# Attention and mixture of experts: q and k scaled by pair of heads, with another order of prologue and tail

## What was changed

It does five things. VectorE scales q and k by the root of the mean square no longer tile by tile (`scale_chunk`, 8 heads of 128 tokens) but by pair of heads over all 512 tokens (`scale_pair`), two pairs ahead of their use. The lists of pieces are ordered anew: three projections go from the prologue to the first iteration, ScalarE and VectorE split Wq after x, and GpSimd makes the four ALiBi row patterns instead of VectorE. The five weighings `wbc` 3 to 7 of the first sequence and its down products move to other places in the tail. Gate and up of the second sequence have a fifth PSUM bank in the tail. The comparison of experts overwrites the part below the diagonal with eight smaller comparisons instead of a full one, a product with a triangle and a maximum.

```diff
-PROLOGUE = [("xT", 0)] + [("qk0", i) for i in range(8)] + [("gl", 0)] + [("v0", i) for i in range(4)]
-PROLOGUE += [("qk1", 0), ("qk1", 1), ("tk", 0), ("tq", 0), ("al", 0), ("qk1", 2)]
+PROLOGUE = [("xT", 0)] + [("qk0", i) for i in range(7)] + [("gl", 0), ("qk0", 7), ("tk", 0), ("v0", 0), ("v0", 1), ("tq", 0)]
+PROLOGUE += [("v0", 2), ("v0", 3), ("al", 0)]
...
 FIRST_SLOTS = [
-    [("tq", 1), ("tk", 1), ("qk1", 3), ("qk1", 4)],
-    [("tq", 2), ("tk", 2), ("qk1", 5), ("ty", 0), ("qk1", 6), ("qk1", 7)],
-    [("tq", 3), ("tk", 3), ("v1", 0), ("ty", 1), ("v1", 1), ("v1", 2), ("v1", 3), ("xT", 0)],
-    [("tq", 4), ("tk", 4), ("qk0", 0), ("ty", 2), ("al", 1), ("qk0", 1), ("qk0", 2)],
-    [("tq", 5), ("tk", 5), ("qk0", 3), ("ty", 3), ("qk0", 4)],
-    [("tq", 6), ("tk", 6), ("qk0", 5), ("ty", 4), ("qk0", 6), ("qk0", 7), ("gl", 0)],
-    [("tq", 7), ("tk", 7), ("v0", 0), ("ty", 5), ("v0", 1)],
-    [("tq", 0), ("tk", 0), ("v0", 2), ("ty", 6), ("v0", 3), ("al", 0)],
+    [("qk1", 0), ("tq", 1), ("tk", 1), ("qk1", 1), ("qk1", 2)],
+    [("qk1", 0), ("tq", 1), ("tk", 1), ("qk1", 1), ("qk1", 2)],
+    [("tq", 2), ("tk", 2), ("qk1", 3), ("ty", 0), ("qk1", 4), ("qk1", 5)],
+    [("tq", 2), ("tk", 2), ("qk1", 3), ("ty", 0), ("qk1", 4), ("qk1", 5)],
+    [("tq", 3), ("tk", 3), ("qk1", 6), ("ty", 1), ("qk1", 7), ("v1", 0)],
...
+    [("tq", 5), ("tk", 5), ("qk0", 0), ("ty", 3), ("qk0", 1), ("qk0", 2)],
+    [("tq", 6), ("tk", 6), ("qk0", 3), ("ty", 4), ("qk0", 4), ("qk0", 5)],
+    [("tq", 7), ("tk", 7), ("qk0", 6), ("ty", 5), ("qk0", 7), ("gl", 0), ("v0", 0)],
+    [("tq", 0), ("tk", 0), ("v0", 1), ("ty", 6), ("v0", 2), ("v0", 3), ("al", 0)],
 ]
 SECOND_SLOTS = [
-    [("tq", 1), ("tk", 1), ("qk1", 0), ("ty", 7), ("qk1", 1), ("qk1", 2), ("qk1", 3)],
-    [("tq", 2), ("tk", 2), ("qk1", 4), ("proj", 0), ("qk1", 5), ("ty", 0), ("qk1", 6), ("qk1", 7)],
...
+    [("tq", 1), ("tk", 1), ("qk1", 0), ("ty", 7), ("qk1", 1), ("qk1", 2)],
+    [("tq", 2), ("tk", 2), ("qk1", 3), ("proj", 0), ("ty", 0), ("qk1", 4), ("qk1", 5)],
+    [("tq", 3), ("tk", 3), ("qk1", 6), ("ty", 1), ("qk1", 7), ("v1", 0), ("v1", 1)],
+    [("xnT", 0), ("tq", 4), ("tk", 4), ("route", 0), ("ty", 2), ("al", 1), ("v1", 2), ("v1", 3), ("gate", 0), ("up", 0)],
     [("tq", 5), ("tk", 5), ("gate", 1), ("up", 1), ("ty", 3), ("gate", 2), ("up", 2)],
...
-    [("wbc", 0), ("wbc", 1), ("wbc", 2), ("ty", 6)] + [("wbc", i) for i in range(3, 8)],
+    [("ty", 6), ("wbc", 0), ("wbc", 1), ("wbc", 2)],
 ]
...
+ALL_PIECES += [(1, "wbc", i) for i in range(3, 8)]
...
+EARLIER_DOWN = (3, 6)
...
+        LATE_BANKS = [ps_s[0][0], ps_s[0][1], ps_w[(RING_END - 2) % RING], ps_w[(RING_END - 1) % RING], ps_s[1][0]]
...
+            def alibi_row_pattern(m):
+
+                pool.tensor_scalar(alQ[:, m, :], rows_f[:, :], row_coef[:, m:m + 1], row_coef[:, NT + m:NT + m + 1],
+                                   ALU.mult, ALU.add).then_inc(al_rows_ready, 1)
...
+                pool.wait_ge(rows_in, 32)
+                for m in range(PAIRS // 2):
+                    alibi_row_pattern(m)
...
                         act.activation(xT_hi[:, :], bank(t, kind)[:, :], ACT.Copy).then_inc(xT_hi_ready, 1)
+                        split_w("q", 0)
                         act.wait_ge(xT_lo_ready, 1)
                         act.activation(xT[:, :], bank(t, kind)[:, :], ACT.Copy).then_inc(xT_copied, 1)
+                        omega_softplus()
...
                 if kind == "pv":
                     pv(t, off, i)
                 elif kind == "tq":
-                    tiles_ = [nth(t, off, N_QK, i // 4 * N_QK // 2 + NT + n) for n in range(NT)]
-                    turn_pair(w, q_tok, i, tiles_ if i % 4 == 0 else ()).then_inc(q_turned, 1)
+                    pe.wait_ge(q_scaled, nth(t, off, PAIRS, i))
+                    turn_pair(w, q_tok, i).then_inc(q_turned, 1)
                 elif kind == "tk":
-                    tiles_ = [nth(t, off, N_QK, i // 4 * N_QK // 2 + n) for n in range(NT)]
-                    turn_pair(w, k_tok, i, tiles_ if i % 4 == 0 else ()).then_inc(k_turned, 1)
+                    pe.wait_ge(k_scaled, nth(t, off, PAIRS, i))
+                    turn_pair(w, k_tok, i).then_inc(k_turned, 1)
...
-                    if (kind, i) == ("qk0", 1):
+                    if (kind, i) == ("xT", 0):
                         turn_u()
-                    if (kind, i) in (("qk0", 3), ("qk0", 5)):
-                        gate_weights((i - 3) // 2)
+                    if (kind, i) in (("qk0", 3), ("qk0", 4)):
...
                 LAST = HD // P - 1
-                earlier_down(0)
                 pe.wait_ge(exp_ready, nth(B - 1, 0, N_S, N_S - 3))
                 late_project(0, range(LAST))
                 piece(B, "pv", H - 2)
                 piece(B, "pv", H - 1)
+                piece(1, "wbc", 3)
+                piece(1, "wbc", 4)
                 late_project(1, range(LAST))
                 pe.wait_ge(exp_ready, nth(B - 1, 0, N_S, N_S - 1))
                 turn_y(B, -1, PAIRS - 1, LATE_TURN_BANKS[0])
+                piece(1, "wbc", 5)
+                piece(1, "wbc", 6)
                 late_project(0, [LAST])
                 late_project(1, [LAST]).then_inc(late_proj, 1)
+                piece(1, "wbc", 7)
+                pe.wait_ge(wbc_used, nth(B - 1, -1, NB - 1, NB - 2))
                 for m in range(HALF, NT):
                     last = late_project(m, range(LAST + 1))
                 last.then_inc(late_proj, 1)
+                earlier_down(0)
+                late_turn(0)
                 earlier_down(1)
-                late_turn(0)
...
@@ -1195,8 +1205,12 @@
                     late_gate_up("up", 0, i)
                     if i == LATE_TURN:
                         late_turn(1)
-                        earlier_down(3).then_inc(down_ready, 1)
+                    if i == LATE_TURN + 1:
                         late_scores(1)
+                    if i in EARLIER_DOWN:
+                        last = earlier_down(2 + EARLIER_DOWN.index(i))
+                        if i == EARLIER_DOWN[-1]:
+                            last.then_inc(down_ready, 1)
...
-            def scale_chunk(t, off, g, i):
-
-                n = g * N_QK // 2 + i
-                dve.wait_ge(rms_ready, nth(t, off, 4, 2 * g + 1 - is_k(i)))
-                dve.wait_ge(qk_copied, nth(t, off, N_QK, n))
-                chunk = (k_tok if is_k(i) else q_tok)[:, tile_of(i), g * HG:(g + 1) * HG, 0:D]
-                dve.tensor_tensor(chunk, chunk, rms[:, g, tile_of(i), is_k(i), :].unsqueeze(2).to_broadcast([P, HG, D]),
-                                  ALU.mult).then_inc(qk_ready, 1)
+            def scale_pair(t, off, m, is_q):
+
+                g = m // (PAIRS // 2)
+                dve.wait_ge(rms_ready, nth(t, off, 4, 2 * g + is_q))
+                dve.wait_ge(qk_copied, nth(t, off, N_QK, g * N_QK // 2 + is_q * NT + NT - 1))
+                heads = slice(2 * m, 2 * m + 2)
+                tokens = (q_tok if is_q else k_tok)[:, :, heads, 0:D]
+                in_group = slice(2 * m - g * HG, 2 * m - g * HG + 2)
+                dve.tensor_tensor(tokens, tokens, rms[:, g, :, 1 - is_q, in_group].unsqueeze(3).to_broadcast([P, NT, 2, D]),
+                                  ALU.mult).then_inc(q_scaled if is_q else k_scaled, 1)
...
-                dve.tensor_tensor(r_ea[:, :, :, :], other, own, ALU.is_gt)
...
+                chain(dve.tensor_tensor(r_ea[:, :, :, :], other, own, ALU.is_gt))
+
+            def route_experts(t, off, chain):
 
                 r_ea, r_eb = compared(t)
-                chain(dve.tensor_tensor(r_eb[:, :, :, :], other, own, ALU.is_ge))
-                chain(dve.tensor_tensor(r_eb[:, :, :, :], r_eb[:, :, :, :],
-                                        ones_tri[:, :, :].unsqueeze(1).to_broadcast([P, NT, E, E]), ALU.mult))
-                chain(dve.tensor_tensor(r_ea[:, :, :, :], r_ea[:, :, :, :], r_eb[:, :, :, :], ALU.max))
+                e2 = r_bi[:, :].rearrange("p (n e) -> p n e", e=E)
+                whole = r_ea[:, :, :, :]
+
+                def below(first, later, at, steps):
+
+                    out = bass.AP(whole.tensor, whole.offset + at, [list(whole.ap[0]), [E * E, NT], *steps])
+                    return dve.tensor_tensor(out, first, later, ALU.is_ge)
+
+                n = E
+                while n > 2:
+                    half = n // 2
+                    for c in range(0, E, n):
+                        last = below(e2[:, :, c:c + half].unsqueeze(2).to_broadcast([P, NT, half, half]),
+                                     e2[:, :, c + half:c + n].unsqueeze(3).to_broadcast([P, NT, half, half]),
+                                     (c + half) * E + c, [[E, half], [1, half]])
+                    n = half
+                twos = e2.rearrange("p n (c s) -> p n c s", s=2)
+                last = below(twos[:, :, :, 0], twos[:, :, :, 1], E, [[2 * E + 2, E // 2]])
+                chain(last)
...
+                unit_u()
```

(133 more changed lines are left out.)

15 lines of the change are left out of this document (removed), and 3 rows, old and new, of tables (FIRST_SLOTS, SECOND_SLOTS).

## The computation

```python
# per sequence: T = 512, C = 128, H = 16 heads of D = 64; E = 16 experts in G = 4 groups, K = 4, TG = 2
def attn(x):
    q, k, v = (x @ W for W in (Wq, Wk, Wv))                  # (T, H, D) each
    q, k = rmsnorm(q) * q_rms_w, rmsnorm(k) * k_rms_w        # over D
    gate = softplus(einsum('thd,hd->ht', k, u / |u|) / sqrt(D))
    bias = -max(i - j, 0) * (softplus(omega) * slopes)[h] * gate[h, j]
    y = softmax(q @ k.T / sqrt(D) + bias, causal) @ v
    return y @ Wproj

def ffn(x):
    scores = sigmoid(x @ router_weight.T); sc = scores + e_bias
    group_scores = sum of the 2 largest sc of each group
    masked = where(group among the TG best, sc, 0)
    tidx = top_k(masked, K)                                   # ties: the lower index
    tw = scores[tidx] / sum * 2.5
    routed = sum over the chosen experts of tw * (silu(x @ g_e) * (x @ u_e)) @ d_e
    return routed + the shared expert's mlp(x)

x = x + layernorm(attn(layernorm(x)))
x = x + layernorm(ffn(layernorm(x)))
```

## Where the time went without the edit

| | |
|---|---|
| time, median of 3 runs | 278.28 us (278.22 to 279.71) |
| the profiled execution | 278.59 us, span 276.8 us on the slowest core (core 4) |
| spans of the 8 cores | 272.6 to 276.8 us |
| TensorE (PE) busy | 238.4 us, 86% of the span |
| VectorE (DVE) busy | 182.6 us, 66% |
| ScalarE (ACT) busy | 142.0 us, 51% |
| GpSimd (POOL) busy | 49.1 us, 18% |
| the three matmuls of one projection piece | 484, 419 and 419 ns |
| a scaling of one tile of q or k (`L1390`, 128x512) | 697 ns, 32 of them |
| an ALiBi row pattern on VectorE (`L1292`) | 1.2 us on the chain for the third of four |
| tail, `L1513`, `L1514`, `L1516`: the comparison's steps | 1.22, 1.64 and 0.68 us |
| first matmul of a projection, first of the scores, last stage | 12.3, 37.2 and from about 216 us |

### Profiler output for the unedited kernel

How to read it: one execution, slowest core, us unless ns; L and a number is a source line. 1 busy time by engine, 2 the same in 40 slices (tenths; PEclk the granted TensorE clock), 3 DMA queues, 4 the chain that set the end, 5 groups by cost and what they waited for, 6 DMA issues and landing times.

```text
span 276.8 us, 6643 instructions; the slowest of 8 cores (272.6 to 276.8 us)
## 1 busy us (share of the span) xinstructions
PE 238.4 (86%) x2675; PEld 195.6 (71%) x2675; DVE 182.6 (66%) x488; ACT 142.0 (51%) x309; POOL 49.1 (18%) x110
## 2 busy tenths in 40 slices
PE   0395789975999998999999899988998899996993
PEld 0264457763768876777997686775875889995893
DVE  2689945679655496955447986798367126499734
ACT  2375858671488768559717767553652020262200
POOL 2274002230022012102201420220202003131012
PEclk9999979999799999999999999999999798888888
DMA  6598001000000000000000000000000000001001
GB/s 141 145 302 208 9 4 38 2 2 0 2 0 5 2 4 0 2 2 2 2 0 4 0 2 4 0 2 2 0 2 4 0 2 0 2 0 38 4 0 38
DMA packets 5550, 6.76 MB, mean 24 GB/s; under 512 B 1200, under 2 KB 3632, under 8 KB 5520
## 3 DMA queue, kind: packets, MB, share of 16 engines
q1 hardware_dynamic: 5168, 6.06, 7.9%
q10 hardware_dynamic: 352, 0.28, 0.6%
HBM read 5.82 MB, written 0.52 MB: 23 GB/s over the span
## 4 chain that ended last, share of the span: by engine, by line
PE 54%; DVE 25%; ACT 8%; issue 6%; DMA 3%; POOL 1%; SPq 0%; POOLq 0%; DVEq 0%; ACTq 0%
PE ps_scores L933 11%; PE ps_work L964 11%; PE ps_work L905 5%; PE ps_work L1104 4%; PE ps_work L907 4%; PE ps_work L906 4%; DVE qk L1390 3%; PE ps_scores L941 3%; DMA hT<-in_Wq 3%; DVE q_lo L1365 3%; PE ps_work L1045 3%; ACT probs L676 2%; DVE ssq L1379 2%; PE ps_work L1169 2%; PE ps_scores L1113 2%
## 5 line engine op out<-in xcount | busy, mean ns | idle before, releaser
L676 ACT ACTIVATE probs<-ps_scores 128x384 f32<-128x384 f32 (+1 forms) x96 | 43.8, 539 | 38.3 <-PE ps_scores L941 38.3
L567 POOL TENSOR_SCALAR_AFFINE_SELECT probs<-probs 128x384 f32<-128x384 f32 x64 | 24.3, 413 | 136.7 <-ACT probs L676 136.7
L964 PE MATMUL ps_work<-v,probs 128*64 128x66 f32 x1280 | 41.1, 223 | 0.2 <-DVE v L1583 0.2
L964 PEld LDWEIGHTS ps_work<-v,probs 128*64 128x64 f32 x1280 | 38.7, 138 | 3.0 <-issue 2.4
L905 PE MATMUL ps_work<-w_lo,xT_hi 128*128 128x512 f32 x48 | 23.3, 484 | 11.2 <-DVE xT_lo L1569 3.2
L933 PE MATMUL ps_scores<-q_lo,k_hi 64*128 64x256 f32 (+2 forms) x128 | 29.4, 455 | 1.7 <-ACT probs L676 1.1
L1379 DVE TENSOR_REDUCE ssq<-sq 128x8 f32<-128x512 f32 x32 | 21.6, 681 | 10.2 <-ACT sq L738 9.8
L1365 DVE SCALAR_TENSOR_TENSOR q_lo<-ps_work,wqk,q_hi 128x512 fp32r<-128x512 f32 x16 | 12.0, 747 | 21.8 <-ACT q_hi L686 21.8
L738 ACT ACTIVATE sq<-ps_work 128x512 f32<-128x512 f32 x32 | 19.5, 610 | 9.6 <-DVE ssq L1379 5.7
L933 PE MATMUL ps_scores<-q_hi,k_lo 64*128 64x256 f32 (+2 forms) x128 | 21.5, 330 | 0.0
L933 PE MATMUL ps_scores<-q_hi,k_hi 64*128 64x256 f32 (+2 forms) x128 | 21.4, 327 | 0.0
(11 more groups left out here) (216 smaller groups left out, 491.4 us busy)
## 6 DMA issues: line engine op xcount, KB each, us to landing
hT<-in_gate_up_T SPq DMA_DIRECT2D x3, 256.0 KB, 7.3
dn<-in_down_T SPq DMA_DIRECT2D x1, 576.0 KB, 9.3
xin<-in_x SPq DMA_DIRECT2D x2, 256.0 KB, 2.9
hT<-in_Wk SPq DMA_DIRECT2D x2, 256.0 KB, 6.9
hT<-in_Wq SPq DMA_DIRECT2D x2, 256.0 KB, 8.4
probs<-in_WkT SPq DMA_DIRECT2D x1, 512.0 KB, 8.6
hT<-in_Wv SPq DMA_DIRECT2D x2, 256.0 KB, 9.2
wp<-in_Wproj SPq DMA_DIRECT2D x1, 512.0 KB, 9.5
```

The lines of the kernel that those rows point to most:

```text
L567: last = pool.affine_select(out=v, in_=v, compare_op=ALU.is_ge, fill=0.0, base=0, pattern=[[0, len(cols)], [1, P]], channel_multiplier=-1)
L676: act.activation(pr[2 * (m % 2) + b][:, c0:c0 + n], ps_s[(3 * m + k) % 2][b][:, skipped:skipped + n], ACT.Exp).then_inc(exp_ready, 1)
L964: last = pe.matmul(y[rows_, i * P:i * P + VW], pr[h % 4][:, at:at + P // 2], vg[g][:, j, c:c + VW], start=(j == 0), stop=(j == i))
```

## Timing with the edit

The edit saved 3.3% of the run time.

The kernel after takes 269.72 us (268.64 to 270.26, 4 runs) where the one before takes 278.25 us (278.07 to 279.71, 4 runs): the ratio is 0.967, 95% interval 0.9628 to 0.9713, so 9.2 us or 3.3% less as the ratio has it (8.5 us between the medians). All times are medians of all executions of a kernel, and the ratios leave out the few executions in which the cores of one die ran at a lower clock or that took over 1.5% longer than the fastest. The profiled execution took 269.55 us with a span of 267.8 us on its slowest core (core 5); the other cores have 263.9 to 267.5 us. The median core went from 274.5 to 265.4 us.

What follows compares the result with a forecast made beforehand. TensorE was taken to bound the kernel, so only its idle time could be won: 5 us prologue, 2 us iterations and 2.5 us tail make 9.5 us, less 1.5 us for the clock, 8 us: 270.3 us (266.0 to 275.0, 8 times in 10).

Steps and rivals of the forecast that it cites:

- The time can only fall by what TensorE now stands idle: Whole kernel: TensorE is busy for 86% of the span with matmuls unchanged, so only its idle time can be won.
- The clock as a loss of 1.5 us: Last seven slices of the span: clock granted 0.8 of full speed, filled gaps may be paid back; 1.5 us taken off.
- The tail, 2.5 us: Tail: late weighings (2.0 us) and bank waits (2.4 us) shrink by work put between, fifth bank, shorter comparison; 2.5 us gained.
- The prologue, 5 us: Before the first scores: TensorE's waits for x's low half, gate weights and ALiBi transpose, 8.3 us, shrink by 5 us.
- 1.3 us for each projection moved out: Prologue to first iteration: three projections, 1.3 us each, make the first scores earlier, but are no gain.
- The iterations, 2 us: Iterations: scaling bursts of four become two a slot, banks come free sooner; 2 us of TensorE's waits behind VectorE saved.
- The range and the direction: Whole kernel: 266.0 to 275.0 us, 8 times in 10; faster by over 0.5%: 0.92, within 0.5%: 0.05, slower: 0.03.
- the way to 281 us: Strongest opposite case: moved work lands without gaps, VectorE's scalings delay banks, lower tail clock; ends at 281 us; slower: 0.03.

## Looking back

### Why the prediction came out right, and where it was wrong

The forecast was 270.3 us (266.0 to 275.0), made of 5 us from the prologue, 2 us from the iterations, 2.5 us from the tail and 1.5 us given back to a lower clock. The time was 269.72 us. The total is right, and its terms are not: prologue and iterations, for which the forecast had 7 us, put the kernel 1.3 us ahead, and the tail, for which it had 1 us net of the clock, won 6.4 us by the run with its edits alone. Two errors of 5 to 6 us cancelled, and that is luck.

**Main cause.** The gain comes from the edits of the tail: with only these the kernel took 0.977 of the time before (6.4 us less), with all others but those 1.000 (0.996 to 1.003). The largest single part that a run shows is the place of the first sequence's down products. Before, the first of them stood directly behind eight small broadcasts whose products VectorE had to weigh, so TensorE waited 1.98 us, and its clock fell behind that wait: on core 0, 18 matmuls took 4.18 us instead of 2.17, the next 14 took 2.53 instead of 1.72, and the granted clock of 212 to 220 us was 0.68 in the mean of the cores. With only the down products moved one place later that stretch had 1.00, the stage shrank from 26.5 to 19.5 us (2.2 us of it a product that only moved), and the kernel took 0.986 of the time before (0.975 to 0.997), 4 us.

The second part is the shorter comparison of experts. On VectorE it took 2.5 us up to its final sum, instead of 3.8 us. Alone it made the kernel before 1.3 us faster (0.995); put back in the kernel after, the long one made it 2.3 us slower, in the second iteration (about 1.8 us) more than in the tail (1.3 us). The two edits together, without the rest, gave 3.4 us (0.988, 0.981 to 0.995), no more than the first alone, so these prices do not add up. For the rest there are only the stages' times: spreading the last two down products among gate and up about 1.9 us, which no run has alone, spread weighings 0.8 and the fifth bank 0.4 us.

**"The time can only fall by what TensorE now stands idle": wrong.** Its busy time itself fell from 238.4 to 234.3 us with the same 2675 matmuls, as a matmul at the lower clock takes about twice the time (18 of them 4.18 us against 2.17). A wait can cost itself and part of the speed of the matmuls behind it.

**The clock as a loss of 1.5 us: wrong in sign.** The forecast read the clock of 0.8 in the last slices of the slowest core as what a dense stretch is granted. Only cores 4 and 5 had such a lasting 0.81; on the other six the clock of the tail was 1.00 except behind the two waits of 2 us and in the last 2 us. With the first wait gone, the clock of 212 to 236 us was 1.00 on all cores. The Trainium skill, in "TensorE: Matmul & The Clock Gate", Part 1, has it that "the default state is throttled, and activity releases the throttle"; the traces here agree as far as the clock fell after TensorE had stood idle and came back while it was busy, with 4.18 against 2.17 us for the same matmuls.

**The tail, 2.5 us: sized too small by 4 us.** The waits were read rightly (2.0 and 2.4 us), but the clock behind them, 1.5 to 2.8 us for the first alone, was left out. The comparison was rightly put at about 1.5 us less on VectorE (1.3 us), but counted in the tail alone. I also gave the credit to the fifth bank and the moved weighings: with four banks the kernel took 269.81 us and with the weighings put back 269.86 us, against 269.72 us (ratios 0.972 and 0.973 against 0.967, with intervals that overlap). What mattered was what stood behind the weighings.

**The prologue, 5 us: wrong.** The forecast had 5 us for the waits of TensorE ahead of the first scores, and 1.3 us for each projection moved out. The waits did shrink, from 8.3 us (low half of x, gate weights, ALiBi transpose) to 4.0 us (1.0 for x, 3.0 for the gate weights), each on the slowest core, and the first scores start 4.0 us earlier. But the three projections that were moved out are 0.70 us each at full clock (three matmuls 0.23 us apart), 2.1 us of those 4.0, so about 2 us are won. The wait for the gate weights did not shrink (2.8 and 3.0 us on the slowest cores, 1.4 and 3.0 us in the median of the cores), though VectorE, freed of the row patterns, had them 2.2 us earlier (22.6 against 24.7 us in the median of the cores): TensorE, with less waiting and one projection fewer in front, came to them 3.6 us earlier (20.0 against 23.6 us). VectorE could have been earlier still, but lost time on small operations beside GpSimd's splits. Rows of VectorE and GpSimd, core 6 after:

```profile
15.27 1.28 POOL L584 TENSOR_TENSOR w_lo<-hT,w_hi 128x512 fp32r<-128x512 f32 x1
15.30 1.27 DVE L1347 TENSOR_TENSOR w_alibi<-r_ga,consts 128x16 f32<-128x16 f32 x1
...
19.09 1.29 POOL L584 TENSOR_TENSOR w_lo<-hT,w_hi 128x512 fp32r<-128x512 f32 x1
19.28 1.15 DVE L1338 TENSOR_TENSOR ms_fix<-ms_fix,msq 128x32 f32<-128x32 f32 x1
...
28.32 0.19 DVE L1338 TENSOR_TENSOR ms_fix<-ms_fix,msq 128x32 f32<-128x32 f32 x1
```

The same 128x32 product takes 1.15 us while GpSimd's product runs and 0.19 us without it. (On the other seven cores it takes 0.19 to 0.52 us, and on some of them the operation behind it has the 1.14 us.) The Trainium skill's "SBUF — State Buffer", section "SBUF: two separate sides", calls the port pair that VectorE and GpSimd share an exclusive lock, also for a VectorE operation with two SBUF inputs against a GpSimd operation that reads SBUF; these rows agree with that.

**The iterations, 2 us: wrong, they gave time back.** The forecast had VectorE's scalings in smaller bursts free the banks sooner. From the first to the last scores the kernel after needs 175.4 us where the one before needs 172.1; 2.1 us of the 3.3 are the moved projections, 1.2 us are lost. TensorE's waits of this stretch on core 3 sum to 10.4 us before and 12.6 us after. In the last slot of the first iteration VectorE now makes the ALiBi columns (2.0 us) and two scalings (1.3 us) before it copies v, and TensorE waits 2.8 us for those copies. Behind this wait the granted clock of 110 to 120 us is 0.83 or less on seven of the eight cores, where it was 1.00 on all before; in exchange the stretch from 60 to 74 us, 0.63 to 0.88 before, is at 1.00. Further, in the feed-forward part of the first sequence it waits 1.7 us for VectorE's product of the gate, which was no wait before. Scaling by pair made the bursts smaller, but put them into slots where VectorE was late. With all but the tail changed, the last scores start even later than before (209.4 against 208.4 us), as the new order with the long comparison needs 16.0 us for the slot behind it, where the order before needs 13.7 us and the kernel after 13.5 us.

**The range and the direction** held, and the way to 281 us that the forecast named (moved work in places without a gap, VectorE later) did show in the iterations, but for about 1 us.

### What to carry to other kernels

Price a wait of TensorE with the clock that may fall behind it: find the stretch whose granted clock is low, look for the wait in front of it, and compare the same matmuls at both levels; here a 2.0 us wait cost 3.5 to 4.8 us on the eight cores of one execution, and on one core of another only itself. So a gain of 1 us next to such a wait, read from one execution, may be no more than a shorter stretch of low clock. Then look at what stands directly behind a short burst that another engine must finish, and put independent matmuls between, before banks are added. When an operation is shortened, look for every place that it serves: the comparison won more in the second iteration than in the tail. Before moved work is counted, take its price as the start-to-start time at full clock (0.70 us a projection here) and not as the sum of overlapping durations (1.32 us).

### What the hardware showed that I had not expected

- Behind a wait of 1.98 us TensorE ran 32 matmuls wholly or in part at the lower clock: they took 5.4 to 6.7 us from start to start on the eight cores of the kernel before, against 3.9 us without the wait. In the kernel with only the shorter comparison the same wait was followed by 3.7 us on core 3, at full clock, and by 5.4 to 6.4 us on the other seven. In the second such place, behind a wait of 2.0 to 2.2 us, the granted clock from 246 to 256 us was 0.71 to 0.83 on all eight cores. Behind the 1.1 us wait of the kernel after it was 0.83 from 240 to 250 us on three cores and 1.00 on five.
- A VectorE product of 128x32 took 1.15 us beside a GpSimd product of 128x512 on core 6 of the kernel after, and 0.19 us alone.
- On cores 4 and 5 of the kernel before, the granted clock was 0.81 from 228 to 246 us, with 1.00 on cores 6 and 7 beside them, and on core 4 it stayed 0.81 to the end; these two were the slowest (276.8 and 276.6 us). Why only those two is open.
